# Context of a causal gate: scanned before the product instead of behind it, and multiplied for even tokens only

## The chip, the cores and the metric

The kernel runs on one core of a Trainium2 chip. A core has TensorE (PE: matrix products into PSUM), VectorE (DVE), ScalarE (ACT), GpSimd (POOL) and SyncE (SP), which here starts all the transfers. Each engine works through its own instructions in order, and they meet by semaphores. The metric is the time of one execution on the device, in microseconds, as the median of several runs.

## The reference

There are 32 sequences of 256 tokens with 256 channels. A first block is attention with f as key and value, and adds to x. A second block takes that sum (x2 in the kernel) through causal averages along the tokens, and adds to it again:

```python
def causal_ema(b, tau_raw):
    alpha = jnp.exp(-jax.nn.softplus(tau_raw))
    # h[t] = alpha * h[t-1] + b[t]
...
ctx = causal_ema(x, tau_ctx)
gate_in = jnp.concatenate([x, ctx], axis=-1)
wg = jax.nn.sigmoid(jnp.einsum('btc,ec->bte', gate_in, Wg) + bg)
gated = x * wg
h1 = jax.nn.gelu(jnp.einsum('btc,hc->bth', x, Wn1) + bn1, approximate=False)
mod = 0.5 + jax.nn.sigmoid(jnp.einsum('bth,dh->btd', h1, cond_256) + condB_bn2)
traces = [causal_ema(gated * mod[..., d], tau[d]) for d in range(32)]   # 32 decays
temporal = sum_d(traces[d] * softmax(blend)[d])
gate = jax.nn.sigmoid(temporal @ Wtemp.T + btemp)
soma = jax.nn.gelu(x @ Wsoma.T + bsoma, approximate=False)
out = (soma * gate) @ Wout.T             # then layer norm with gamma and beta, and + x
```

The change touches the gate `wg`: its input is x and the context `ctx` of the same token, and `Wg` has a half for each.

## The kernel before

The sequences are worked on in 16 pairs (NB = 2), 512 tokens to a pair (N), channels in two tiles of 128 (CT). Matrix products of 32-bit precision are made of three passes in the fp32r type: a tensor is split into a high part and the rest (x2h and x2l, WH and WL), and `thrice` (L915 to L917) adds high x high, low x high and high x low.

The program is a software pipeline. Stage s does the attention of pair s + 1 and its way up to the gate, the near and far parts of the 32 causal averages of pair s, and the output of pair s - 1. Stages -1 (`first`) and 0 (`second`) are the prologue, stages 1 to 14 are steady (12 in a loop, 2 behind it), and `last` and `final` are the epilogue. For each engine a function `steady` lists the calls of a stage in the order in which that engine does them; the lists of prologue and epilogue are written out in the same way. No planner runs when the kernel is built: the order is in the text.

In a stage, for the next pair: `scores` and its row minimum `least`, `exps`, `turn_prob` (transposes), the product `attend`, `residual` (x2), `turn_x2` (x2 with channels on partitions, in the PSUM tile attP), `x2_high`, `x2_whole` and `x2_low`. From there two branches: `hidden`, `hidden_shift`, `hidden_sum`, `hidden_gelu`, `hidden_high`, `hidden_low`, `mods`, `mods_tanh`, `keep_mods`, `mods_high`, `mods_low` and `turn_mods` make the 32 modulations of a token, and the gate goes through tailP: `gate_sums` (TensorE), `context` (VectorE, L1750), `gate_tanh` (ScalarE, L748), `gate` (VectorE, L1758, into gT).

The context is not computed by itself. The causal average is linear, so the kernel scans the product:

```python
for k in range(CT):
    thrice(tailP[:, e, :], blocks(Wg, CT + k, e), both(x2h, x2l, k), k == 0, False)
for k in range(CT):
    ins = thrice(tailP[:, e, :], blocks(Wg, k, e), both(before_h, before_l, k), False, k == CT - 1)
```

The weights are prepared once (`gate_weights`: the second half becomes the sum of both, the first is multiplied by -alpha), `before_h` is x2h shifted by a token through a padding of two zeros, and the scan of the sums h[t] = alpha h[t-1] + sum[t] gives the gate's argument.

The averages of pair s follow in `near_unit` 0 to 23 (TensorE into nearP0 and nearP1 in turn, VectorE multiplies by gT into one of five prod buffers, GpSimd adds them up in `add` 1 to 15) and in `turn_gated`, `states`, `weigh_states`, `far`. For pair s - 1 there are `sum_far`, `temporal`, `output`, `squares`, `scale_output` and `finish`, which use tailP before the gate does. GpSimd also subtracts the bias from the next x (`next_queries`), makes the low part of the next keys (`next_keys_low`), and `leaving` and `residual_beta`. The tables `early`, `late` and `carry` for `far` are copied once by `far_rows` on VectorE.

## Time and profile before

| | |
|---|---|
| runs | 641.39 us median of 3 (641.2 to 642.74) |
| profiled execution | 638.04 us, its span 636.1 us |
| granted TensorE clock over the span | 0.994 |
| TensorE busy | 619.9 us (97%), 3692 instructions |
| VectorE busy | 557.9 us (88%), 1084 instructions |
| GpSimd busy | 456.7 us (72%), 333 instructions |
| ScalarE busy | 344.4 us (54%), 738 instructions |
| traffic | 48.02 MB, 75 GB/s |

Matmuls overlap: one begins while the ones before it still drain, so the durations of single matmuls add up to more than the time they take together. The share of busy time is an average over prologue, steady part and epilogue. In the chain that ended last each piece is the time until the next piece of the chain begins.

### The profile page before, as it was taken

The page shows a single profiled execution, that of the slowest core. Times are in us where ns is not written, and L with a number is a line of the kernel's source. Part 1 is how long each engine was busy: PE and PEld are TensorE (multiplying, and loading weights), DVE is VectorE, ACT ScalarE, POOL GpSimd, SP SyncE. Part 2 cuts the span into 40 slices and gives each one's busy share as a digit, 9 for nine tenths or more (in the row PEclk, how much of TensorE's full clock was granted, in tenths as well). Part 3 has the DMA queues.
Part 4 walks back from the last instruction along what each step waited for, and adds up shares of the span by engine and source line. Part 5 has one row for each costly group of instructions (what it writes and reads, how often), then busy time and mean ns, then how long its engine had stood idle before and what let it go on. Part 6 is the DMA issues. An engine that isn't in the chain of part 4 may idle for free.

```text
span 636.1 us, 12042 instructions
## 1 busy us (share of the span) xinstructions
PE 619.9 (97%) x3692; PEld 548.6 (86%) x3692; DVE 557.9 (88%) x1084; ACT 344.4 (54%) x738; POOL 456.7 (72%) x333
## 2 busy tenths in 40 slices
PE   8898899999999999999999999999999999999995
PEld 6686798898989989898898989889898988889894
DVE  6899689898989989898997989899898989989987
ACT  5862364656546464654647465464745646464324
POOL 2438768859497795949769594976959597695881
PEclk9999899999999999999999999999999999999999
DMA  8610040314123030401313041121313113100001
GB/s 275 224 48 0 1 150 34 116 54 129 33 73 108 33 115 33 148 33 66 104 44 115 33 144 37 60 92 63 115 33 121 60 41 108 67 1 2 33 1 68
DMA packets 14928, 48.02 MB, mean 75 GB/s; under 512 B 1938, under 2 KB 2104, under 8 KB 14904
## 3 DMA queue, kind: packets, MB, share of 16 engines
q1 hardware_dynamic: 14904, 47.73, 22.3%
q8 instruction: 12, 0.20, 0.1%
q14 instruction: 12, 0.10, 0.0%
HBM read 39.30 MB, written 8.42 MB: 75 GB/s over the span
## 4 chain that ended last, share of the span: by engine, by line
PE 87%; DVE 6%; DMA 3%; issue 1%; POOL 1%; ACT 1%; SPq 0%; POOLq 0%; DVEq 0%; ACTq 0%
PE nearP L949 13%; PE tailP L915 11%; PE tailP L917 11%; PE tailP L916 11%; PE recP L1062 8%; PE attP L974 8%; PE attP L926 5%; PE recP L1120 3%; PE attP L915 2%; PE attP L916 2%; PE attP L917 2%; PE recP L926 2%; PE recP L1119 2%; PE recP L1123 2%; PE recP L1121 2%
## 5 line engine op out<-in xcount | busy, mean ns | idle before, releaser
L372 POOL TENSOR_TENSOR acc<-acc,prod 128x960 f32<-128x960 f32 (+14 forms) x240 | 293.3, 1222 | 71.0 <-DVE prod L1529 58.0
L1529 DVE TENSOR_TENSOR prod<-nearP,gT 128x384 f32<-128x384 f32 (+10 forms) x351 | 173.3, 513 | 13.6 <-PE nearP L949 12.1
L949 PE MATMUL nearP<-ms,near 128*128 128x256 f32 (+4 forms) x512 | 149.3, 364 | 2.4 <-DVE prod L1529 2.4
L949 PEld LDWEIGHTS nearP<-ms,near 128*128 128x128 f32 x512 | 88.9, 191 | 15.7 <-issue 3.3
L915 PE MATMUL tailP<-x2h,WH 128*128 128x512 f32 x192 | 77.2, 402 | 0.0
L917 PE MATMUL tailP<-x2l,WH 128*128 128x512 f32 x192 | 76.0, 396 | 0.0
L916 PE MATMUL tailP<-x2h,WL 128*128 128x512 f32 x192 | 75.9, 395 | 0.0
L1062 PE MATMUL recP<-gn,lv 128*128 128x256 f32 x256 | 63.6, 379 | 0.1
L379 POOL TENSOR_TENSOR rstd<-varE,negHalf 128x4 f32<-128x4 f32 x15 | 15.3, 1018 | 67.2 <-ACT varE L691 67.2
L974 PE MATMUL attP<-kT,xT 128*128 128x256 f32 x240 | 59.3, 392 | 2.5 <-DVE WL L1488 2.1
L974 PEld LDWEIGHTS attP<-kT,xT 128*128 128x128 f32 x240 | 45.6, 195 | 9.8 <-issue 2.3
L1062 PEld LDWEIGHTS recP<-gn,lv 128*128 128x128 f32 x256 | 46.8, 189 | 4.9 <-DVE Hw L1674 0.6
L422 POOL TENSOR_TENSOR lv<-mN,leave 128x1024 f32<-128x1024 f32 x16 | 38.0, 2376 | 13.2 <-ACT mN L738 13.2
L355 POOL TENSOR_TENSOR knl<-kn,knh 128x1024 fp32r<-128x1024 f32 x16 | 37.8, 2362 | 9.3 <-ACT knh L550 9.3
L566 ACT ACTIVATE prob<-attP,negmax 128x256 f32<-128x256 f32 x60 | 27.9, 469 | 30.3 <-DVE negmax L1599 30.2
L1599 DVE TENSOR_REDUCE negmax<-attP 128x2 f32<-128x512 f32 x30 | 20.6, 686 | 26.6 <-PE attP L974 26.6
L1674 DVE TENSOR_TENSOR Hw<-recP,wrep 128x512 f32<-128x512 f32 x64 | 43.7, 682 | 0.1
L917 PEld LDWEIGHTS tailP<-x2l,WH 128*128 128x128 f32 x192 | 36.1, 188 | 8.7
L1750 DVE TENSOR_TENSOR_SCAN tailP<-alphaX,tailP 128x256 f32<-128x256 f32 x64 | 40.7, 681 | 3.0 <-PE tailP L917 2.5
L916 PEld LDWEIGHTS tailP<-x2h,WL 128*128 128x128 f32 x192 | 36.2, 189 | 7.3
L915 PEld LDWEIGHTS tailP<-x2h,WH 128*128 128x128 f32 x192 | 36.2, 188 | 6.7
L349 POOL TENSOR_TENSOR xT<-bias,xT 128x1024 f32<-128x1024 f32 x15 | 36.1, 2404 | 7.0 <-DMA bias<-bias_rows 7.0
(200 smaller groups left out, 1581.7 us busy)
## 6 DMA issues: line engine op xcount, KB each, us to landing
xT<-in_x_chn SPq DMA_DIRECT2D x16, 512.0 KB, 3.4
kT<-in_f_chn SPq DMA_DIRECT2D x16, 512.0 KB, 5.3
kn<-in_f_pos SPq DMA_DIRECT2D x16, 512.0 KB, 3.3
xn<-in_x_pos SPq DMA_DIRECT2D x16, 512.0 KB, 3.4
out<-y SPq DMA_DIRECT2D x15, 512.0 KB, 2.7
bias<-bias_rows SPq DMA_DIRECT2D x15, 256.0 KB, 4.5
prod<-in_weights SPq DMA_DIRECT2D x1, 640.0 KB, 6.8
acc<-in_weights SPq DMA_DIRECT2D x1, 512.0 KB, 6.6
```

The costliest lines, as they stand in the source:

```text
L372: pool.tensor_tensor(d, d, src, ALU.add).then_inc(near_pool, 1)
L422: pool.tensor_tensor(lv[:, :, :, :], mN[:, :, :].unsqueeze(2).to_broadcast(each), leave[:, :, :].unsqueeze(1).to_broadcast(each), ALU.mult ...
L915: pe.matmul(dst, l[0], r[0], start=first, stop=False)
L916: pe.matmul(dst, l[1], r[0], start=False, stop=False)
L917: return pe.matmul(dst, l[0], r[1], start=False, stop=last)
L926: ins = pe.transpose(dst[:, i * P:(i + 1) * P], src_of(i), ident[:, :])
L949: ins = pe.matmul(p[:, at:at + CHN * k], near[:, j, t * P:(t + 1) * P], ms[:, pr, :].rearrange("p (c k) -> p c k", k=CH)[:, :, 0:k], start ...
L974: ins = pe.matmul(scoreP[:, b, t * S:(t + 1) * S], qT[:, k, b, t * P:(t + 1) * P], kT[:, k, b, :], start=(k == 0), stop=(k == CT - 1))
L1062: ins = pe.matmul(recP[:, k, (m % 2) * D:(m % 2 + 1) * D], lv[:, b * ST + m * REP // CS, at:at + REP, :].rearrange("p c n -> p (c n)"), gn ...
L1529: dve.tensor_tensor(dst, src, gv, ALU.mult).then_inc(near_dv, 1)
L1674: dve.tensor_tensor(Hw[:, 2 * k:2 * k + 2, b, :], recP[:, k, :].rearrange("p (m d) -> p m d", d=D), wrep[:, :].unsqueeze(1).to_broadcast([ ...
L1750: dve.tensor_tensor_scan(v, alphaX[:, 0:1].to_broadcast([P, S]), v, 0.0, ALU.mult, ALU.add).then_inc(scan_dv, 1)
```

## The change

The context is now scanned for itself: `context` runs on x2 in attP, before any product. ScalarE and VectorE split it into ctxh and ctxl (`context_high`, `context_low`), for even tokens alone. `context_product` multiplies these 256 tokens of a pair by the context half of Wg, into the bank attP[:, 1]. `context_put` copies the result into the even half of tailP, and times alpha into the odd half, because the context of an odd token is alpha times that of the even token before it plus the odd token itself. `gate_sums` adds to that the products of x2: even tokens by the x half of Wg, odd tokens by the sum of both halves (Wa, 512 new columns of WH and WL). So that each half lies together, x2h, x2l, hs and the gate's columns of tailP hold the tokens by parity: all even ones, then all odd ones. `x2_high`, `x2_low`, `soma_gelu`, `hidden_high`, `hidden_low` and `gate` read or write by parity (`by_parity`, `parity`); gT, x2T and soma stay in the order of tokens. The padding is gone. `output` marks only the first product into a bank as the one that starts.

All orders of all engines are written anew. Three places follow, first before, then after; the first two are of stage 13, which is written out and has the order of the loop.

On TensorE, the end of the first half of the gate, mods (hs, Wn2), near units, and the beginning of the second half of the gate (tailP from x2h).

```order
L915 MATMUL tailP<-x2h,WH 128x512
L916 MATMUL tailP<-x2h,WL 128x512
L917 MATMUL tailP<-x2l,WH 128x512
L1134 MATMUL attP<-hs,Wn2h 128x512 [waits hsl_dv]
L1135 MATMUL attP<-hs,Wn2l 128x512
L949 MATMUL nearP0<-ms,near 128x256 [waits near_dv]
L949 MATMUL nearP0<-ms,near 128x256
L949 MATMUL nearP1<-ms,near 128x256 [waits near_dv]
L949 MATMUL nearP1<-ms,near 128x256
L915 MATMUL tailP<-x2h,WH 128x512 [waits y_dv]
L916 MATMUL tailP<-x2h,WL 128x512
L917 MATMUL tailP<-x2l,WH 128x512
```

Now, from the last pass of the context product (ctxl is the low part of the context) to the beginning of the gate's first half:

```order
L964 MATMUL attP<-ctxl,WH 128x256
L996 MATMUL nearP1<-ms,near 128x256 [waits near_dv]
L996 MATMUL nearP1<-ms,near 128x256
L996 MATMUL nearP0<-ms,near 128x256 [waits near_dv]
L996 MATMUL nearP0<-ms,near 128x256
L1184 MATMUL attP<-hs,Wn2h 128x512 [waits hsl_dv]
L1185 MATMUL attP<-hs,Wn2l 128x512
L996 MATMUL nearP1<-ms,near 128x256 [waits near_dv]
L996 MATMUL nearP1<-ms,near 128x256
L1211 MATMUL tailP<-x2h,WH 128x256 [waits put_sb]
L1211 MATMUL tailP<-x2h,WL 128x256
L1211 MATMUL tailP<-x2l,WH 128x256
```

The gate's passes have 256 columns and wait for context_put (put_sb) where they waited for finish (y_dv). mods stands ahead of both halves of the gate, and the context product and two near units stand ahead of mods.

On VectorE, from the last weigh_states (Hw) over the output's scale and finish (gamma_beta, y), hidden_sum (hidden2) and hidden_low (hs) to the scans (alphaX, tailP):

```order
L1674 TENSOR_TENSOR Hw<-recP,wrep 128x2x256 [waits st_ps]
L1691 TENSOR_TENSOR tailP<-tailP,gamma_beta 128x512 [waits sq_act]
L1705 SCALAR_TENSOR_TENSOR y<-tailP,rstd,x2b 128x256 [waits y_out0,scaled_dv,x2b_pool,rstd_pool]
L1705 SCALAR_TENSOR_TENSOR y<-tailP,rstd,x2b 128x256
L1741 TENSOR_TENSOR attP<-attP,hidden2 64x512 [waits h2_sb]
L1529 TENSOR_TENSOR prod<-nearP0,gT 128x2x192 [waits near_pool,near_ps]
L1691 TENSOR_TENSOR tailP<-tailP,gamma_beta 128x512 [waits sq_act]
L1529 TENSOR_TENSOR prod<-nearP1,gT 128x2x160 [waits near_pool,near_ps]
L1732 TENSOR_TENSOR hs<-attP,hs 64x512 [waits hsh_sb]
L1705 SCALAR_TENSOR_TENSOR y<-tailP,rstd,x2b 128x256 [waits scaled_dv]
L1705 SCALAR_TENSOR_TENSOR y<-tailP,rstd,x2b 128x256
L1750 SCALAR_TENSOR_TENSOR tailP<-alphaX,tailP 128x256 [waits g_ps]
```

Now, with the scans of the second half (alphaX, attP), which follow the low part of x2 (x2l), and the low part of the context (ctxl):

```order
L1591 TENSOR_TENSOR prod<-nearP0,gT 128x288 [waits near_pool,near_ps]
L1744 TENSOR_TENSOR x2l<-attP,x2h 128x512 [waits x2T_sb]
L1820 TENSOR_TENSOR ctxl<-attP,ctxh 128x256 [waits ctxh_sb]
L1812 SCALAR_TENSOR_TENSOR attP<-alphaX,attP 128x256 [waits x2l_dv]
L1812 SCALAR_TENSOR_TENSOR attP<-alphaX,attP 128x256
L1753 TENSOR_TENSOR tailP<-tailP,gamma_beta 128x512 [waits sq_act]
L1820 TENSOR_TENSOR ctxl<-attP,ctxh 128x256 [waits ctxh_sb]
L1591 TENSOR_TENSOR prod<-nearP1,gT 128x288 [waits near_pool,near_ps]
L1803 TENSOR_TENSOR attP<-attP,hidden2 64x512 [waits h2_sb]
L1591 TENSOR_TENSOR prod<-nearP0,gT 128x2x256 [waits near_pool,near_ps]
L1767 SCALAR_TENSOR_TENSOR y<-tailP,rstd,x2b 128x256 [waits y_out0,scaled_dv,x2b_pool,rstd_pool]
```

The scans stand between x2_low and scale_output, and context_low of each half behind a scan, all ahead of hidden_sum. Before, the scans stood behind hidden_low, and waited for the gate's sums (g_ps).

On VectorE, in the prologue: the copies of far_rows (early, late from y), before in the second stage between near products and hidden_low:

```order
L1674 TENSOR_TENSOR Hw<-recP,wrep 128x2x256 [waits st_ps]
L1460 COPY early<-y 32x16 x2
L1462 COPY late<-y 32x16
L1460 COPY early<-y 32x16
L1462 COPY late<-y 32x16
L1460 COPY early<-y 32x16
L1462 COPY late<-y 32x16
L1463 COPY late<-y 32x128
L1529 TENSOR_TENSOR prod<-nearP1,gT 128x288 [waits near_pool,near_ps]
L1732 TENSOR_TENSOR hs<-attP,hs 64x512 [waits hsh_sb]
```

Now ahead of the first row minimum (negmax), in the opening part:

```order
L1463 COPY gn<-tailP 32x256 [waits c_bias_ps]
L1523 COPY early<-y 32x16 x2
L1525 COPY late<-y 32x16
L1523 COPY early<-y 32x16
L1525 COPY late<-y 32x16
L1523 COPY early<-y 32x16
L1525 COPY late<-y 32x16
L1526 COPY late<-y 32x128
L1661 TENSOR_REDUCE negmax<-attP 128x2 [waits score_ps]
L1532 TENSOR_TENSOR prod<-prod 128x512 [waits w_in0]
```

All eight copies moved from the second stage to the opening. On GpSimd `next_queries` moved from behind add(9) to behind add(1), and `next_keys_low` from behind add(12) to behind `leaving`.

The core of the diff (the lists of calls of the other engines, semaphores and names are left out):

```diff
-        PAD = 2
-        x2hP, x2lP = sb("x2h", [P, CT, NB, PAD + S], F32R), sb("x2l", [P, CT, NB, PAD + S], F32R)
...
+        x2h, x2l = sb("x2h", [P, CT, 2, NB, S // 2], F32R), sb("x2l", [P, CT, 2, NB, S // 2], F32R)
+        ctxh, ctxl = (sb(n, [P, CT, NB, S // 2], F32R) for n in ("ctxh", "ctxl"))
...
+        def by_parity(v):
+            return v.rearrange("p (b i q) -> p q b i", b=NB, q=2)
+        def parity(v):
+            return v.rearrange("p (q b i) -> p q b i", b=NB, q=2)
...
-                    act.activation(soma[:, pr, t, :], tailP[:, t, :], ACT.Gelu,
+                    act.activation(by_parity(soma[:, pr, t, :]), parity(tailP[:, t, :]), ACT.Gelu,
...
-                    act.copy(x2h[:, t], attP[:, t, :].rearrange("p (b s) -> p b s", s=S))
+                    act.copy(x2h[:, t], by_parity(attP[:, t, :]))
...
+                def context_high(k):
+                    need(act, scan_dv, (s + 1) * 4 + (k + 1) * NB)
+                    need(act, cx_ps, (s + 1) * 2)
+                    act.copy(ctxh[:, k], attP[:, k, :].rearrange("p (b i q) -> p b i q", b=NB, q=2)[:, :, :, 0])\
+                       .then_inc(ctxh_sb, 1)
+                def context_put(e):
+                    need(act, cx_ps, (s + 2) * 2)
...
+                        need(act, y_dv, (s - 1) * 4 + 2 * e + 2)
...
+                    c = attP[:, 1, e * S:(e + 1) * S]
+                    act.copy(tailP[:, e, 0:S], c)
+                    act.activation(tailP[:, e, S:], c, ACT.Copy, scale=alphaX[:, 0:1]).then_inc(put_sb, 1)
...
+                    need(pe, ctxl_dv, (s + 1) * 2 + 1)          # in hidden
...
+                def context_product(e):
+                    need(pe, ctxl_dv, (s + 2) * 2)
                     for k in range(CT):
-                        thrice(tailP[:, e, :], blocks(Wg, CT + k, e), both(x2h, x2l, k), k == 0, False)
-                    for k in range(CT):
-                        ins = thrice(tailP[:, e, :], blocks(Wg, k, e), both(before_h, before_l, k),
-                                     False, k == CT - 1)
+                        ins = thrice(attP[:, 1, e * S:(e + 1) * S], blocks(Wg, CT + k, e), (ctxh[:, k], ctxl[:, k]),
+                                     k == 0, k == CT - 1)
+                    ins.then_inc(cx_ps, 1)
+                def gate_sums(e):
+                    need(pe, put_sb, (s + 1) * 2 + e + 1)
+                    for q, w in enumerate((Wg, Wa)):
+                        for k in range(CT):
+                            h, l = x2h[:, k, q], x2l[:, k, q]
+                            at = blocks(w, k, e)
+                            for v, x in zip((at[0], at[1], at[0]), (h, h, l)):
+                                ins = pe.matmul(tailP[:, e, q * S:(q + 1) * S], v, x, start=False,
+                                                stop=(k == CT - 1 and x is l), skip_group_check=True)
...
-                    dve.tensor_tensor(x2l[:, k], attP[:, k, :].rearrange("p (b s) -> p b s", s=S),
+                    dve.tensor_tensor(x2l[:, k], by_parity(attP[:, k, :]),
...
-                        v = tailP[:, t, b * S:(b + 1) * S]
+                        v = attP[:, k, b * S:(b + 1) * S]
                         dve.tensor_tensor_scan(v, alphaX[:, 0:1].to_broadcast([P, S]), v, 0.0,
...
+                def context_low(k):
+                    need(dve, ctxh_sb, (s + 1) * 2 + k + 1)
+                    dve.tensor_tensor(ctxl[:, k], attP[:, k, :].rearrange("p (b i q) -> p b i q", b=NB, q=2)[:, :, :, 0],
+                                      ctxh[:, k].bitcast(F32), ALU.subtract).then_inc(ctxl_dv, 1)
...
-                    dve.scalar_tensor_tensor(out=gT[:, pa, t, :], in0=tailP[:, t, :], scalar=1.0,
-                                             in1=x2T[:, t].rearrange("p b s -> p (b s)"),
+                    g = gT[:, pa, t, :].rearrange("p (b i q) -> p b i q", b=NB, q=2)
+                    dve.scalar_tensor_tensor(out=g, in0=tailP[:, t, :].rearrange("p (q b i) -> p b i q", q=2, b=NB),
+                                             scalar=1.0, in1=x2T[:, t].rearrange("p b (i q) -> p b i q", q=2),
...
-                dve.tensor_tensor(wg[:, 1, :], wg[:, 1, :], wg[:, 0, :], ALU.add).then_inc(c_wg, 1)
-                dve.wait_ge(c_wg, 1)
-                dve.tensor_scalar(wg[:, 0, :], wg[:, 0, :], alphaX[:, 0:1], -1.0, ALU.mult, ALU.mult)\
-                   .then_inc(c_wg, 1)
+                dve.tensor_tensor(both_x, wg[:, 1, :], wg[:, 0, :], ALU.add).then_inc(c_wg, 1)
...
                 t.add(1)
+                t.next_queries()
                 t.add(2)
```

## Rows read from the trace of the kernel before

**Rows 1.** The chain that ended last: start us, us, what; scores at three stages' starts

```profile
73.02 1.99 PE attP L974 x8
...
110.60 1.80 PE attP L974 x8
...
559.40 1.79 PE attP L974 x8
```

**Rows 2.** Busy us by stretch: us, PE, PEld, DVE, ACT, POOL (x), PEclk, DMA, GB/s

```profile
0.00:73.30 73.30, 64.52 (x325) 52.21 (x326) 62.09 (x142) 40.66 (x87) 34.99 (x35) 0.95 0.35 119
...
260.20:297.60 37.40, 37.40 (x227) 33.47 (x227) 33.15 (x64) 20.88 (x45) 28.65 (x21) 1.00 0.23 77
```

**Rows 3.** Who waits for whom, TensorE, 73 to 596 us: total, times, longest

```profile
PE attP L974 <- DVE WL L1488: 2.1, 1, 2.1
```

**Rows 4.** The chain again, attention and the gate's two runs in one stage

```profile
235.95 0.12 PE attP L915
...
237.26 0.12 PE attP L917
...
250.80 0.30 PE tailP L915
...
253.44 0.24 PE tailP L917
...
254.61 0.23 PE tailP L915
...
257.18 0.24 PE tailP L917
```

**Rows 5.** VectorE's forms in one stage: count, busy us, mean ns, idle before

```profile
L1682 DVE TENSOR_TENSOR x2l<-attP,x2h 128x512 fp32r<-128x512 f32 x2 | 1.4, 679 | 0.0
...
L1529 DVE TENSOR_TENSOR prod<-nearP,gT 128x256 f32<-128x256 f32 x1 | 0.4, 406 | 0.0
...
L1529 DVE TENSOR_TENSOR prod<-nearP,gT 128x128 f32<-128x128 f32 x1 | 0.3, 292 | 0.0
L1529 DVE TENSOR_TENSOR prod<-nearP,gT 128x64 f32<-128x64 f32 x1 | 0.2, 246 | 0.0
```

**Rows 6.** ScalarE's forms in the same stage

```profile
L647 ACT ACTIVATE prob<-tailP 128x256 f32<-128x256 f32 x4 | 1.5, 380 | 1.0 <-PE tailP L917 1.0
...
L631 ACT CAST x2h<-attP 128x512 fp32r<-128x512 f32 x2 | 1.2, 596 | 1.0 <-PE attP L926 1.0
```

**Rows 7.** VectorE's waits in the same stage

```profile
DVE negmax L1599 <- PE attP L974: 1.8, 1, 1.8
DVE x2n L1664 <- PE attP L917: 0.9, 2, 0.4
```

**Rows 8.** VectorE's timeline in the prologue: start us, us, instruction

```profile
53.98 3.19 DVE L1460 COPY early<-y 32x16 f32<-32x16 f32 x2
...
57.27 0.17 DVE L1460 COPY early<-y 32x16 f32<-32x16 f32 x1
...
59.21 0.44 DVE L1529 TENSOR_TENSOR prod<-nearP,gT 128x288 f32<-128x288 f32 x1
```

**Rows 9.** GpSimd's timeline, prologue and end; in brackets the idle before

```profile
10.21 2.38 POOL L355 TENSOR_TENSOR knl<-kn,knh 128x1024 fp32r<-128x1024 f32 x1 [8.19 <-ACT knh L550]
...
55.58 3.18 POOL L372 TENSOR_TENSOR acc<-acc,prod 128x704 f32<-128x704 f32 x2
...
605.56 14.03 POOL L372 TENSOR_TENSOR acc<-acc,prod 128x768 f32<-128x768 f32 x12 [0.36 <-DVE prod L1529]
```

**Rows 10.** TensorE's timeline in the prologue

```profile
59.79 0.47 PE L949 MATMUL nearP<-ms,near 128*128 128x256 f32 x2 [1.07 <-DVE prod L1529]
```

**Rows 11.** Busy us by stretch, two microseconds of the prologue

```profile
64.00:66.00 2.00, 2.00 (x11) 2.00 (x10) 1.13 (x2) 0.92 (x2) 1.47 (x2) 0.50 0.00 0
```

**Rows 12.** Weight loads of the attention product, all of the span

```profile
L915 PEld LDWEIGHTS attP<-knh,probTh 128*128 128x128 f32 x120 | 22.7, 189 | 1.2 <-DVE probTl L1614 0.9
```

More of the change, by code:

```diff
@@ L433, in _ @@
             first.next_keys_low()
+            second.next_queries()
             first.residual_beta()
             first.leaving()
+            second.residual_beta()
             second.add(1)
@@ L439, in _ @@
             second.add(4)
-            second.next_queries()
             second.add(5)
@@ L767, in _ @@
             first.prob_high(1)
-            weights_high(1)
             weights_high(0)
             near_high(range(0, 4))
+            weights_high(1)
             near_high(range(4, 8))
             first.next_keys_high()
-            near_high(range(8, 12))
             first.x2_high(0)
             first.x2_whole(0)
+            near_high(range(8, 12))
             first.x2_high(1)
             first.x2_whole(1)
+            first.context_high(0)
             second.exps(0)
+            second.exps(1)
@@ L779, in _ @@
+            first.context_high(1)
             first.hidden_shift()
-            second.exps(1)
+            second.prob_high(0)
+            second.prob_high(1)
             first.hidden_gelu()
             first.hidden_high()
-            second.prob_high(0)
+            first.context_put(0)
+            near_high(range(12, 16))
+            first.context_put(1)
+            first.mods_tanh()
             first.gate_tanh(0)
-            second.prob_high(1)
-            first.mods_tanh()
+            first.gate_tanh(1)
@@ L787, in _ @@
             first.keep_mods()
-            first.gate_tanh(1)
-            near_high(range(12, 16))
             first.keep_turned_mods()
+            second.soma_gelu(0)
+            second.x2_high(0)
+            second.x2_whole(0)
             second.keep_gated(0)
-            second.x2_high(0)
+            second.x2_high(1)
+            second.x2_whole(1)
             second.keep_gated(1)
-            second.x2_whole(0)
-            second.soma_gelu(0)
-            second.x2_high(1)
+            second.context_high(0)
@@ L797, in _ @@
+            second.context_high(1)
+            second.hidden_shift()
             second.soma_gelu(1)
-            second.x2_whole(1)
-            second.hidden_shift()
+            second.next_keys_high()
+            second.context_put(0)
             second.hidden_gelu()
+            weights_high(2)
             second.hidden_high()
+            second.context_put(1)
+            second.gate_tanh(0)
+            second.gate_tanh(1)
             second.mods_tanh()
             second.keep_mods()
-            weights_high(2)
@@ L1086, in output @@
                         for k in range(CT):
[L1087 to L1088 removed]
+                            for i, (v, w) in enumerate(((tailh, Wo[0]), (tailh, Wo[1]), (taill, Wo[0]))):
+                                ins = pe.matmul(tailP[:, b, t * D:(t + 1) * D], v[:, k, at], w[:, k, :],
+                                                start=(t == 0 and k == 0 and i == 0), stop=(k == CT - 1 and i == 2),
+                                                skip_group_check=True)
                     ins.then_inc(o_ps, 1)
@@ L1192, in _ @@
             first.turn_x2(0)
+            second.scores(0)
             first.turn_x2(1)
-            second.scores(0)
             second.scores(1)
             first.hidden()
-            first.gate_sums(0)
             second.turn_prob(0)
             second.turn_prob(1)
+            first.context_product(0)
+            first.context_product(1)
+            second.attend(0)
+            first.gate_sums(0)
+            first.mods()
             first.gate_sums(1)
-            first.mods()
-            second.attend(0)
             second.attend(1)
@@ L1769, in stages @@
                     residual, weigh_states, x2_low, scale_output, finish, mods_high, mods_low, hidden_low,
-                    hidden_sum, context, gate)
+                    hidden_sum, context, context_low, gate)
             first, second = stages(*phase(-1)), stages(*phase(0))
@@ L1895, in steady @@
+                t.context_low(0)
+                t.context(1)
+                t.scale_output(0)
+                t.context_low(1)
                 t.near_unit(15)
-                t.x2_low(0)
+                t.hidden_sum()
                 t.near_unit(16)
-                t.x2_low(1)
+                t.finish(0)
+                t.hidden_low()
+                t.scale_output(1)
                 t.near_unit(17)
-                t.weigh_states(1, 1)
-                t.scale_output(0)
-                t.finish(0)
```

418 lines of the change are left out of this document (217 added, 201 removed).

## The prediction, made before the changed kernel ran

> **What bounds the kernel now.** I read the busy time by stretch first, then who waits for whom, then the chain, then the forms of instruction with their durations. Of the 636.1 us span, 523.6 are fourteen equal stages of 37.40 us: the first scores matmuls of a stage stand in the chain at 73.02 for the first of them, at 110.60 for the next and, twelve stages later, at 559.40 [rows 1], and (559.40 - 110.60) / 12 = 37.40. In such a stage TensorE is busy for all 37.40 us at full granted clock, VectorE for 33.15, GpSimd for 28.65, ScalarE for 20.88 [rows 2]. A busy share of 100% could still hide waits, so the second view matters: from 73 to 596 us TensorE waits for another engine once, for 2.1 us, and that is at the start of the first of these stages [rows 3]. So in the steady part the chain is TensorE's issue, and what a stage costs is the sum of its matmuls' issue distances. Before it lie 73.0 us of prologue, in which VectorE is busy 62.09 of 73.30 us and TensorE's clock averages 0.95 [rows 2], and behind it 636.1 - 73.0 - 523.6 = 39.5 us of epilogue.
>
> **The gate's matmuls.** The mean duration that the forms show for a matmul is a latency; the chain shows the distance at which matmuls follow one another, and that is what counts. Before, a stage has two runs of 12 passes of 512 columns for the gate. The chain has the last of the first run at 253.44 (0.24 us) after a start at 250.80, and the second run from 254.61 to 257.18 + 0.24 [rows 4]: 2.88 + 2.81 = 5.69 us. After, the context product has 2 x 6 passes and the gate 2 x 12, all of 256 columns. The nearest form is the attention product, 12 passes of fp32r, 256 columns, each with its own weights: 235.95 to 237.26 + 0.12 [rows 4], thus 1.43 us, 0.119 a pass. 36 of these are 4.28 us, and one longer head in each of the runs (0.30 against 0.23 at 250.80) some 0.05. 5.69 - 4.33 = 1.36: TensorE's stage falls to 36.04 us. Its other passes are the same in number and width; where they stand changes no sum.
>
> **What VectorE and ScalarE pay.** The four scans stay four scans of 256 elements, from another bank. New on VectorE are two subtractions of 256 elements in the context's low part; the product form of that size takes 406 ns [rows 5], so at most 0.81 us. 33.15 + 0.81 = 33.96, 2.1 below TensorE's 36.04. New on ScalarE are two context_high and four passes of context_put, 256 elements each: at 380 ns [rows 6] 2.3 us, so 23.2 us of 36, with room. Four kinds of passes there and three on VectorE also change to reading or writing every second element, or to two interleaved halves. At their price of today (x2h 596 ns [rows 6], x2l 679 ns [rows 5]) this costs nothing; the trace does not show a step of two. The nearest row is the last near product, 64 elements each 8 apart in PSUM: 246 ns, where the one with pairs of neighbours, 128 elements, takes 292 [rows 5]. The larger forms grow by about 1.07 ns an element (679 - 406 over 256), so on their line 64 elements would be at 201 ns: 45 ns more, at worst 0.7 ns an element. I take zero, since a fixed part of a short instruction explains 45 ns as well, and keep 0.7 ns for the range.
>
> **Do the waits fit?** I laid one stage out by adding durations in each engine's new order, from its first near unit at 0. The new chain inside a stage is x2 transposed, scanned, split in high and low, multiplied, put into the gate's bank, completed there. TensorE would reach turn_x2 at 18.4 us (the residual ends near 17.9), hidden at 25.9 (context_low of the first half near 25.0), the context product at 29.1 (second half near 27.2), mods at 31.0 (hidden_low near 30.5), the gate's first half at 31.7 (context_put near 31.6) and its second half at 33.6, where context_put stands behind finish on VectorE (near 32.5) and keep_mods on ScalarE and ends near 33.9. That is a wait of 0.3 us, with two near units and turn_mods behind it on TensorE. VectorE waits in that layout some 1.5 to 2 us a stage: for the high part of prob, for attention, for the states and for context_high, which stands behind squares on ScalarE. Before, its longest waits were 1.8 for the scores and 0.9 for attention [rows 7]; the first mostly goes, since two near units and a sum now stand ahead of the row minimum. So the cover of 2.1 us is nearly used up: the stage comes to 36.04 at the least; I take 36.3, and 14 x (37.40 - 36.3) = 15.4 us. GpSimd now takes next_queries after its first addition and must wait there for the next xT and bias, near 11 to 13 us of a stage by my layout; its 28.65 us of work and the wait for the variance still end with VectorE's last near unit, so I cost it at nothing. With that cover gone, the five prod buffers would hold up VectorE.
>
> **Prologue.** In the second stage VectorE copies the far rows between its near units: two of the copies take 3.19 us, and all eight hold up the near products from 53.98 to 59.21 [rows 8]. GpSimd adds all that time, and copies start where its instructions end, as at 55.58 [rows 9]; a copy that waits for nothing takes 0.17 [rows 8]. In the new order they come near 8 us, where GpSimd stands idle until 10.21 [rows 9], and should take 1.4 in all, in time that VectorE spends waiting for the scores. Behind the block TensorE was idle 1.07 us before 59.79 [rows 10], and then had granted clock 0.50, the 1.2 GHz level, in 64 to 66 [rows 11] and as much on either side, about 6 us; at 2.4 GHz these are 3. Gain 5.2 + 3. Against it: the context's serial steps in both prologue stages (scan, high, low, product, put, before the gate's passes), 1.5 to 2.5 us each by the same durations, in place of 24 passes that stood there; together 3.7. Net 4.5 us, with ends at 0 (TensorE falls to half clock elsewhere, since the first stage now leaves it idle longer) and 8.
>
> **Epilogue.** GpSimd's last twelve additions, 14.03 us from 605.56 [rows 9], set the end, and they are unchanged. Behind them finish of the last pair but one now precedes scale_rows, and the order of halves changes: 0.8 us lost, ends -0.5 and 2.
>
> **Sum.** -15.4 - 4.5 + 0.8 = -19.1 us against the profiled execution's 638.04 us: 618.9. The runs' median is 641.39, 3.35 above it; I take the same difference from it: 622.3, rounded to 622.
>
> **Rivals.** (1) A step of two costs VectorE. x2_low and gate (two of 512 each) and context_low (two of 256) are 2,560 elements a stage; at 0.7 ns, 1.8 us. VectorE then has 35.8 us of work and with 1.5 us of waits it, not TensorE, sets the stage at 37.2: 14 x 0.2 = 2.8, and with the ends of the program 635. The Trainium skill (Advanced Engine Details and Errata, Memory Cachelines) says that PSUM is read in lines of two fp32 values and that two consecutive elements should be neighbours for best throughput; by that rule these passes slow down. No row here shows a step of two, and the 45 ns of the 64-element form fit it as well as they fit a fixed part.
> (2) Slower: the same passes at twice their time. x2_low, gate and hidden_low, five of 0.53 us (512 x 1.03 ns), and context_low's 0.54, add 3.2; 33.96 + 3.2 + 1.5 = 38.7 a stage, 14 x 1.3 = 18 more and 656. It decides from the point where these passes together cost over 1.9 us extra. Against it stands that the 64-element row is not near twice its line.
> (3) Half-width passes cost their weight load: a load shows 0.189 us [rows 12], 36 of them would be 6.8, above the 5.69 removed: stage 38.5, 653. The attention row speaks plainly against it, since it has a load for each pass too.
> (4) The waits grow: ScalarE's context_high and context_put each come one instruction later than in my layout, VectorE and TensorE lose another 0.8 us: stage 37.1, gain 4.2 + 3.7, 633.
> (5) Everything hides: stage 36.05, prologue 8 less, 641.4 - 18.9 - 8 + 0.5 = 615.
>
> **How the numbers follow.** Forecast 0.54, with its own range 617 to 627; (5) 0.13; (4) 0.12; (1) 0.12; (2) 0.07; (3) 0.02. The range from 614 to 636 takes in all but (2), (3) and the edges. A measurement of this kernel can tell about 0.3%, 1.9 us, from no change. (1) and (4) hold most of what could fall within that, 0.05; slower is (2), (3) and a little of (1) and (4): 0.10; faster 0.85.
>
> **What would show it.** In the new profile: the distance of scores between stages (36.3); 256-column gate passes at 0.119 us in the chain; x2l near 680 ns and the low context near 400, or longer (rivals 1, 2); VectorE near 34 us busy of a stage; TensorE's waits in a stage on ScalarE's copies into tailP under 0.5 us; the far rows' copies short and no half clock near 64 us. I am wrong if VectorE's share in a stage comes to 97% or more with TensorE waiting for it, or if the steady part gives back less than 8 us.

## The result and the profile after

The changed kernel takes 624.54 us (median of 4 runs, 624.43 to 624.72), the kernel before 641.3 (640.62 to 642.74): a ratio of 0.9736, 95% interval 0.9719 to 0.9753. It is faster by 16.8 us; 622 with a range of 614 to 636 was predicted, a gain of 19.4.

The chain that ended last in the profile after (start us, us, what), scores of three stages, and in one stage what stands around the gate's two runs:

```profile
72.21 1.73 PE attP L1021 x8
...
108.70 1.73 PE attP L1021 x8
...
281.10 0.46 DVE prod L1591
...
285.01 0.64 DVE prod L1591
...
285.69 0.50 PE nearP L996 x2
286.19 1.40 PE tailP L1211 x12
...
288.05 1.40 PE tailP L1211 x12
...
546.42 1.73 PE attP L1021 x8
```

Against [rows 1], a stage is (546.42 - 108.70) / 12 = 36.48 us instead of 37.40. The gate's runs of 12 narrow passes take 1.40 us each, 0.117 a pass, where a run of wide ones took 2.8 [rows 4]. And for 4.6 us, from 281.10 to 285.69, the chain is VectorE's: TensorE's near unit at 285.69 had to wait for the product before it. It lost some 0.28 us by that (an estimate: the last pass of mods, 512 columns at 0.23 us, began at 285.18 in the timeline).

Busy time by stretch, with the columns of [rows 2]: two pieces of the prologue, one stage, and the last 10 us of that stage.

```profile
28.00:32.00 4.00, 0.51 (x2) 0.40 (x2) 4.00 (x9) 1.99 (x8) 0.00 (x0) 0.86 0.73 214
32.00:36.00 4.00, 4.00 (x16) 3.29 (x16) 3.82 (x9) 2.34 (x6) 1.87 (x1) 0.50 0.41 153
...
254.60:291.07 36.47, 36.35 (x239) 33.03 (x239) 33.85 (x66) 23.04 (x50) 28.82 (x21) 1.00 0.21 79
...
281.10:291.10 10.00, 9.88 (x77) 9.20 (x76) 9.75 (x21) 5.91 (x12) 7.36 (x9) 1.00 0.13 52
```

VectorE has 33.85 us of work in a stage and ScalarE 23.04. Nearly all of VectorE's idle time lies before 281; in the last 10 us it has 0.25.

The forms in one stage (count, busy us, mean ns, idle before):

```profile
L1744 DVE TENSOR_TENSOR x2l<-attP,x2h 128x512 fp32r<-128x512 f32 x2 | 1.4, 682 | 0.0
...
L1820 DVE TENSOR_TENSOR ctxl<-attP,ctxh 128x256 fp32r<-128x256 f32 x2 | 0.8, 420 | 0.0
...
L591 ACT ACTIVATE soma<-tailP,cols 128x512 f32<-128x512 f32 x2 | 1.5, 743 | 0.0
...
L640 ACT CAST x2h<-attP 128x512 fp32r<-128x512 f32 x2 | 1.2, 586 | 3.8 <-PE attP L973 3.8
```

x2l and x2h now read PSUM by parity and take what they took in order (679 and 596 [rows 5, 6]); the low context reads every second element and takes 420. soma, which ScalarE now writes with a step of two, takes 743 where it took 690 before.

The timeline of the prologue (start us, us, instruction, in brackets the idle before and what ended it), VectorE's and GpSimd's lines, and one of TensorE with its longest wait of the whole span:

```profile
7.95 0.17 DVE L1523 COPY early<-y 32x16 f32<-32x16 f32 x1
...
18.92 2.84 DVE L1541 TENSOR_SCALAR acc<-acc,woMean 128x256 f32<-128x256 f32 x2
...
23.45 2.48 DVE L1548 TENSOR_TENSOR WL<-prod,WH 128x512 fp32r<-128x512 f32 x1
25.86 1.48 DVE L1550 TENSOR_TENSOR WL<-prod,WH 128x1280 fp32r<-128x1280 f32 x1
...
18.95 2.40 POOL L357 TENSOR_TENSOR xT<-bias,xT 128x1024 f32<-128x1024 f32 x1 [6.52 <-DMA bias<-bias_rows]
23.03 2.35 POOL L363 TENSOR_TENSOR knl<-kn,knh 128x1024 fp32r<-128x1024 f32 x1 [1.69 <-ACT knh L559]
...
31.63 1.19 PE L1153 MATMUL attP<-x2h,WH 128*128 128x512 f32 x2 [3.49 <-DVE ctxl L1820]
```

The far rows' copies are short now (3.19 us for two before [rows 8]). But TensorE waits 3.49 us for the low context before hidden, at 31.63, and then has half its clock (0.50, the 1.2 GHz level) in 32 to 36, as it had before in 64 to 66 [rows 11]. VectorE is busy all that time, and two of its entries, 2.84 and 2.48 us, are long: each runs beside a GpSimd pass of 1024 columns and ends 0.4 to 0.6 us behind it.

**Where the 16.8 us are.** In the two profiles the span falls by 636.1 - 622.9 = 13.2: steady part 14 x (37.40 - 36.48) = 12.9; prologue 1.3 (the first near units of the steady part at 71.75, half a microsecond ahead of the scores, against 73.02); epilogue 1.0 lost. The other 3.5 are what lies between the profiles and the medians: the profiled execution of the kernel before took 638.04 us, 3.3 under its median, that of the changed kernel 624.72, 0.2 above its own. The kernel before varies ahead of its steady part (last run below).

### The profile page after: what moved, and what is told of

It reads as the page before. It is cut to its first block, busy times and chain, and to the rows that moved or that the text cites. A ratio compares the mean times of both kernels' runs of the same rounds, so it can differ in the third digit from the quotient of the medians.

```text
span 622.9 us, 12617 instructions
## 1 busy us (share of the span) xinstructions
PE 602.2 (97%) x3884; PEld 541.0 (87%) x3884; DVE 570.3 (92%) x1116; ACT 379.2 (61%) x835; POOL 458.3 (74%) x331
## 4 chain that ended last, share of the span: by engine, by line
PE 79%; DVE 14%; issue 3%; ACT 1%; POOL 1%; DVEq 0%; DMA 0%; SPq 0%; POOLq 0%; ACTq 0%
PE nearP L996 12%; PE recP L1109 9%; PE attP L1021 8%; PE tailP L1211 7%; PE tailP L1135 6%; PE attP L973 5%; PE tailP L962 5%; PE tailP L963 5%; PE tailP L964 5%; DVE prod L1591 5%; PE attP L962 2%; PE recP L973 2%; PE attP L964 2%; PE attP L963 2%; DVE y L1767 2%
## 5 line engine op out<-in xcount | busy, mean ns | idle before, releaser
L996 PEld LDWEIGHTS nearP<-ms,near 128*128 128x128 f32 x512 | 84.2, 189 | 23.7 <-DVE prod L1591 10.8
L640 ACT CAST x2h<-attP 128x512 fp32r<-128x512 f32 x32 | 18.8, 587 | 56.9 <-PE attP L973 56.9
L1812 DVE TENSOR_TENSOR_SCAN attP<-alphaX,attP 128x256 f32<-128x256 f32 x64 | 40.5, 679 | 0.0
L415 POOL TENSOR_TENSOR x2b<-x2n,gamma_beta 128x1024 f32<-128x1024 f32 x16 | 38.5, 2404 | 0.0
L621 ACT CAST tailh<-recP 128x512 fp32r<-128x512 f32 x30 | 17.5, 585 | 32.8 <-DVE recP L1686 32.8
L1211 PE MATMUL tailP<-x2h,WH 128*128 128x256 f32 x128 | 35.9, 280 | 0.3 <-ACT tailP L731 0.2
L1211 PE MATMUL tailP<-x2l,WH 128*128 128x256 f32 x128 | 35.7, 279 | 0.0
L1211 PE MATMUL tailP<-x2h,WL 128*128 128x256 f32 x128 | 35.7, 279 | 0.0
L613 ACT ACTIVATE tailP<-tailP,cols 128x512 f32<-128x512 f32 x30 | 19.9, 662 | 26.0 <-PE tailP L964 26.0
L1135 PE MATMUL tailP<-WH,tailh 128*128 128x256 f32 x120 | 34.9, 291 | 0.0
```

The lines of the kernel that those rows point to most:

```text
L996: ins = pe.matmul(p[:, at:at + CHN * k], near[:, j, t * P:(t + 1) * P], ms[:, pr, :].rearrange("p (c k) -> p c k", k=CH)[:, :, 0:k], start ...
L1135: ins = pe.matmul(tailP[:, b, t * D:(t + 1) * D], v[:, k, at], w[:, k, :], start=(t == 0 and k == 0 and i == 0), stop=(k == CT - 1 and i = ...
L1211: ins = pe.matmul(tailP[:, e, q * S:(q + 1) * S], v, x, start=False, stop=(k == CT - 1 and x is l), skip_group_check=True)
```

## The experiments

Beside these runs the kernel before had medians from 639.9 to 640.7 us, beside the changed kernel 641.3; so up to some 1.4 us between one of these runs and the changed kernel's 624.54 may not be the edit's.

**The order alone.** The new form put into the old orders of three engines:

```diff
 t.x2_low(0)
+t.context(0)
 t.near_unit(16)
 t.x2_low(1)
+t.context_low(0)
+t.context(1)
 t.near_unit(17)
```

> The parity form and the context product of even tokens put into the orders of the kernel before, on TensorE, VectorE and ScalarE, with the new steps inserted behind the steps that feed them (prologue and steady stage; GpSimd's order and the last stages are the changed kernel's). Theory (arithmetic decides: TensorE's columns are the bound and slack covers the new chain): stage 36.3 to 36.7, time 626 to 633. Rival (the order is needed: scan, high part, low part, product, copies and gate sums are serial, and TensorE waits for them in the old places): stage 37.0 to 38.5, time 633 to 655.

Measured: 686.79 us, ratio 1.0763 (1.0716 to 1.081). The rival held, and even its numbers were too kind. The chain of old_order:

```profile
123.05 1.80 PE attP L1021 x8
...
269.20 1.23 DVE attP L1812 x2
...
271.45 0.41 DVE ctxl L1820
...
275.53 0.70 DVE hs L1794
...
278.52 0.46 ACT tailP L731
279.02 1.67 PE tailP L1211 x12
...
604.25 1.79 PE attP L1021 x8
```

A stage is (604.25 - 123.05) / 12 = 40.10 us. From 265.4 to the gate's run at 279.02 TensorE has 0.75 us of the chain (mods): x2's low part, scans, low context, hidden, copies follow one another, and TensorE's work that could cover them is done. In the new order the output's two runs, far's two and two near units stand between the turned x2 and the context product. So the form costs 2.7 us a stage in these places of the old order, and the new order gives back 3.6; of the 46.9 us that the run loses, 38 lie in its fourteen stages. GpSimd keeps the new order there and waits 3.8 us a stage for the variance, but of the steady stages only the last two have it in the chain. Another placing in the old order was not tried.

**What bounds a stage.** Three runs: 8 of 24 gate passes left out, the low context subtracted twice, and near unit 17 moved ahead of what it seemed to wait for.

```diff
-for v, x in zip((at[0], at[1], at[0]), (h, h, l)):
+for v, x in ((at[0], h), (at[0], l)):
```

> Changed kernel without the gate's products of x2's high part with the low parts of the weights: 8 of the 24 passes of 256 columns in a stage are left out (the gate loses that part of its precision), 8 x 0.117 = 0.94 us of TensorE; no other engine's work changes. Prediction's step (TensorE's columns are the bound in the steady stage): stage 35.5 to 35.65 instead of 36.48, time 610.5 to 613. Rival (with 36.48 the chain of x2, scan, context and gate, or VectorE with 33.85 us of work, has become the bound): stage 36.0 to 36.4, time 618 to 624.

Measured: 622.51 us, 2.0 under the changed kernel; a stage is (544.34 - 72.19) / 13 = 36.32, 0.16 less for 0.94 us of work less. The rival held. The chain of this run at the end of a stage, and its busy time there:

```profile
72.19 1.73 PE attP L1021 x8
...
280.30 0.46 DVE prod L1591
...
289.03 0.29 DVE prod L1591
...
289.37 0.73 PE nearP L996 x2
...
544.34 1.73 PE attP L1021 x8
```

```profile
280.30:290.10 9.80, 9.20 (x69) 8.39 (x68) 9.63 (x21) 5.82 (x12) 7.25 (x8) 1.00 0.13 54
```

VectorE fills 9.63 of these 9.80 us, the chain is VectorE's from 280.30 to 289.37, and TensorE now waits for its last near products before the next stage.

```diff
+dve.tensor_tensor(spare[:, k], even, ctxh[:, k], ALU.subtract)   # even: tokens of attP
 dve.tensor_tensor(ctxl[:, k], even, ctxh[:, k], ALU.subtract).then_inc(ctxl_dv, 1)
```

> Changed kernel with the context's low part subtracted twice (the first time into a spare tile): VectorE gets two passes of 256 columns, 0.81 us by their 0.406 to 0.42 us, more per stage; nothing else changes. Prediction's step (TensorE is the bound, VectorE has 2.5 us of slack in a stage of 36.48): stage 36.45 to 36.65, time 624 to 627. Rival (VectorE is full from the scans to the gate, so what is added there reaches TensorE whole): stage 37.1 to 37.3, time 633 to 636.

Measured: 626.11 us. Its scores, from the chain:

```profile
73.49 1.73 PE attP L1022 x8
...
547.81 1.73 PE attP L1022 x8
```

(547.81 - 73.49) / 13 = 36.49: the stage takes 0.83 us more of VectorE's work, where it has idle time before 281, for 0.01. But the steady part starts 1.3 us later, 73.49 against 72.21: from 11 us on the prologue leaves VectorE hardly any idle time, and TensorE's wait ahead of hidden grows from 3.5 to 4.0 us. The prediction's step held for work at this place; no run adds work to VectorE behind 281.

```diff
 t.far(1)
+t.near_unit(17)
 t.context_product(0)
 t.context_product(1)
-t.near_unit(17)
```

(and on VectorE its product ahead of scale_output(1))

> Changed kernel with one move in the steady stage: near unit 17 goes ahead of the context product on TensorE and ahead of the second output scaling on VectorE. Theory (the 0.44 us by which a stage exceeds the arithmetic's 36.04 is mostly one wait of near unit 19 for unit 17's product): stage 36.15 to 36.25 instead of 36.48, time 620 to 621.5. Rival (the wait only moves to the output's finish and the gate's second run, since VectorE is full there): stage 36.40 to 36.55, time 623.5 to 625.5.

Measured: 624.39 us, no difference. Its chain, and one weight load of the timeline (PEld; in brackets the idle before and what ended it):

```profile
72.66 1.73 PE attP L1021 x8
...
285.93 1.65 PE tailP L1211 x12
...
546.09 1.73 PE attP L1021 x8
```

```profile
285.88 0.19 PEld L1211 LDWEIGHTS tailP<-x2h,WH 128*128 128x128 f32 x1 [0.16 <-ACT tailP L731]
```

The wait before the near unit is gone, and a stage is (546.09 - 72.66) / 13 = 36.42, so 0.06 of 0.44 was gained. The rival's numbers held, but not its reason: VectorE is out of the chain here. The context product now stands 0.4 us later, and the gate's first run waits for ScalarE's copy (`context_put`, L731) behind it: the run takes 1.62 to 1.65 us in nearly every stage instead of 1.40.

**The far rows.** Their copies (eight, where the expectations say seven) put back in the changed kernel, and moved alone in the kernel before (VectorE's orders):

```diff
-far_rows()                    # far_back, from the opening
 second.near_unit(14)
+far_rows()
 second.near_unit(15)
...
-far_rows()                    # far_only, from behind weigh_states(1, 0)
 even_rows()
+far_rows()
 blend_weights()
```

> Changed kernel with the seven copies of the far rows put back into the second stage of the prologue, behind near unit 14. Prediction's term (their block cost 5.2 us of VectorE and 3 us of half clock there): the first steady near unit 5 to 8 us later, time 629.5 to 632.5. Rival (what made them long was GpSimd's traffic at that moment, and with the new order less waits behind them): copies of 0.16 to 0.33 us, 1 to 2 us in all, time 625 to 627.

> Kernel before with one move: the seven copies of the far rows go from the second stage of the prologue into VectorE's idle time of the opening, ahead of the blend. The prediction's term: 5.2 us of VectorE and 3 us of half clock fall away, the first scores of the steady stage start at 65 to 69 us instead of 73.02, time 6 to 8 us under the kernel before. Rival (the copies are long only beside GpSimd's first sums, and the wait ahead of the steady stage is for these sums or for the weights' low parts, which stay): 1 to 3 us under the kernel before.

Measured: far_back 627.39, 2.85 more than the changed kernel; the steady scores start at 75.66, 3.45 later. The copies take 2.2 us (63.52 to 65.72), TensorE waits 1.39 for the product behind them, and its clock stays whole: between the two theories, nearer the rival. far_only 637.99 against 640.3 for the kernel before, ratio 0.997 (0.9938 to 1.0001): 2.3 us, not told apart from nothing. In its profile, of 633.49 us, the steady scores are at 68.55 instead of 73.02 and there is no half clock from 52 to 72 us; ahead of these scores TensorE waits 2.18 us for the weights' low parts, as it did in [rows 3]. That profiled execution is the fastest of its ten, so its 4.5 us are partly chance. So the term of 8.2 us was too large: 2.3 to 2.9 by the times.

**The opening.** First only the order, to bring hidden forward:

```diff
 keep_wrep()
-centred_output()
+weights_low(0)
 first.row_inverse()
 first.residual(0)
 first.residual(1)
-weights_low(0)
```

(with the blend's exponents and weights ahead, the scan ahead of the second maxima, centred_output behind the second probabilities; run opening), then with one wait on GpSimd (run opening_pool):

> Changed kernel with its opening alone reordered: the residual's sums of the first stage no longer stand behind the centring of the output weights, the low parts of the gate's weights are made ahead of them instead of behind, and the exponents of the first blend go ahead of the first keys. Theory (the opening's VectorE line holds TensorE): hidden starts at 27.5 to 28.5 us instead of 31.63, TensorE's idle time of 3.49 us ahead of it shrinks under 1 us, no half clock between 31 and 37 us, the first steady near unit at 66 to 68.5 us instead of 71.7, time 619 to 622. Rival (the second stage of the prologue is bound by VectorE, whose work is the same): hidden earlier but the first steady near unit within 1 us of 71.7, time 623.5 to 625.

> The reordered opening (run opening), and beside it one wait: GpSimd begins the second stage's queries only when VectorE has made the low parts of the first weights. Theory (a VectorE pass with both inputs in SBUF stands nearly still while a GpSimd pass of 1024 columns runs): the subtraction of 1280 columns takes 1.4 to 1.6 us instead of 3.68, the residual starts about 2 us earlier, and the time falls by 1.5 to 3 us from 629.3 to 626 to 628. Rival (it was long for another reason, and the later queries only hold the second scores): subtraction still over 3 us, time 629 to 631.

Measured: opening 629.26 us, 4.7 slower than the changed kernel; both theories fell. Its timeline, VectorE, GpSimd and TensorE:

```profile
9.32 3.42 DVE L1495 TENSOR_SCALAR prod<-prod,blR 128x32 f32<-128x32 f32 x8
...
19.62 3.68 DVE L1550 TENSOR_TENSOR WL<-prod,WH 128x1280 fp32r<-128x1280 f32 x1
...
19.27 2.68 POOL L357 TENSOR_TENSOR xT<-bias,xT 128x1024 f32<-128x1024 f32 x1 [6.71 <-DMA bias<-bias_rows]
...
25.40 0.83 PE L973 MATMUL attP<-ident,x2n 128*128 128x128 f32 x4 [2.52 <-DVE x2n L1726]
```

The subtraction of 1.48 us took 3.68: it ended 1.35 us after GpSimd's pass (21.95), nearly all that it takes alone, so it stood still beside it. The blend's eight passes at 9.32, moved ahead of the maxima and so beside GpSimd's pass from 10.18 to 12.56, took 3.42 us instead of 1.26. TensorE's wait moved to 25.40. opening_pool: 626.36 us, 2.9 less, as its theory said; the same line in its timeline:

```profile
19.82 1.49 DVE L1551 TENSOR_TENSOR WL<-prod,WH 128x1280 fp32r<-128x1280 f32 x1
```

This is still slower than the changed kernel (the blend's passes take 3.40 us here too), as was a version with more moves (opening2; the pieces are parts of one order):

```diff
+second.least(0)               # behind context_low(0), and least(1) behind context(1)
 first.context(1)
...
+pool.wait_ge(w_low[0], 1)
 first.next_queries()
```

> Changed kernel with another opening: both score maxima ahead of the gate's sum and the blend, the first weights' low parts ahead of the residual with GpSimd's queries waiting for them, the scan of the first half ahead of the second stage's maxima, the centring of the output weights behind the second stage's probabilities. Theory (the idle time of 3.49 us ahead of hidden and the half clock behind it are what the prologue lost): hidden at 27.5 to 28.8 us instead of 31.63, clock 1.00 from 24 to 48 us, first steady near unit 3 to 6 us earlier than 71.7, time 618.5 to 621.5. Rival (VectorE's sum of work up to the steady stage binds, whatever stands first): hidden earlier, but the first steady near unit within 1 us of 71.7, time 623.5 to 625.5.

Measured: 626.56 us. Hidden came at 30.32, but VectorE was busy for only 1.37 us of 24 to 28 and 2.47 of 32 to 36, waiting for x2 and the context's high part, and centred_output now stood in the full stretch behind. Neither range held, since the steady scores came 2.0 us later than in the changed kernel (74.24). The rival's point explains why nothing was gained: in the changed kernel VectorE is busy for 24.35 of the 25 us from 11 to 36, so moving work of its own gains little. What can go is the time in which GpSimd holds it up. opening3 keeps most of the order and does that:

```diff
-first.least(0) gate_weights() first.least(1)
+first.least(0) mods_weights() first.least(1) gate_weights()
...
 centred_output()
+both_low()          # low part of the gate's summed weights, out of weights_low(0)
...
+pool.wait_ge(c_wlow, 1)
 first.next_queries()
+pool.wait_ge(w_low[0], 1)
 first.next_keys_low()
```

> Changed kernel with VectorE's passes on SBUF alone taken out of the way of GpSimd's passes of 1024 columns in the opening, and its order otherwise kept: both maxima ahead of the gate's sum; the low part of the gate's summed weights split off and put behind the centring of the output weights; GpSimd's second queries wait for it, its second keys for the other low parts. Theory (VectorE has no idle time from 11 to 72 us, and 5 us of its busy time there are passes that GpSimd stretched): centring's two passes 0.62 us instead of 2.84, the 512-column low part 0.69 instead of 2.48, hidden at 28 to 28.8 us instead of 31.63, the first steady near unit at 67.5 to 69 us instead of 71.7, time 620.5 to 622.5. Rival (GpSimd's passes, now later, stretch other VectorE passes by as much, or hold the second scores): time 624 to 626.5.

> The opening of opening3 and the steady stage of near17 together. Theory (both act, in different stretches): 0.5 to 1 us under opening3. Rival (near17's 0.06 us a stage is within what executions differ by): the same as opening3 within 0.4 us.

(best3 has near17's diff beside this one.)

Measured: opening3 622.26 us, best3 620.42 (620.0 to 620.99), ratio to before 0.9678 (0.9653 to 0.9703), so 4.1 us under the changed kernel, which was not timed beside it. The timeline of opening3, and its busy time by stretch:

```profile
20.49 0.62 DVE L1543 TENSOR_SCALAR acc<-acc,woMean 128x256 f32<-128x256 f32 x2
21.02 0.68 DVE L1549 TENSOR_TENSOR WL<-prod,WH 128x512 fp32r<-128x512 f32 x1
...
30.26 0.70 PE L1155 MATMUL attP<-x2h,WH 128*128 128x512 f32 x2 [1.70 <-DVE ctxl L1825]
```

```profile
32.00:36.00 4.00, 2.94 (x23) 2.53 (x22) 4.00 (x10) 3.91 (x7) 1.47 (x1) 1.00 0.63 202
```

The centring is 0.62 instead of 2.84, the low part 0.68 instead of 2.48, and the clock stays at 1.00 (in 28 to 32 too). The time lies in the range of the theory, though the run also moves `mods_weights` and the gate's sum, and their share is not measured. Hidden is 1.4 us earlier (30.26), less than the 3 expected, since the second maximum came at 14.32, 1.4 later than in the profile after, behind scores that wait for inputs; the steady scores start at 69.86 instead of 72.21. best3's stages are 36.42 like near17's, opening3's 36.49 like the changed kernel's; the 1.84 us between them are more than the theory's 0.5 to 1, and 14 x 0.07 is 1 us of them. The rest is ahead of the steady part (scores at 69.00 and 69.86) in the same code: opening3's first scores waited 0.87 us for an input's DMA and began at 7.35 instead of 6.87, which explains half of it; the other half stays open.

**The kernel before, once more.**

> The kernel before, profiled once more: its executions lie in two groups, about 635 to 638.5 and 639.9 to 641.4 us, and the first profile (638.04) was of the lower group. Theory A (they differ in the prologue): stages 37.40 us as in the first profile, the first steady scores later than 73.02 us by as much as the time is above 638.04. Theory B (a wait that comes in all stages in some executions): stage 0.2 us longer, the start the same. An execution of the lower group leaves it open.

Measured: 640.0 us. The beginning of hidden in the first profile, then in this one with two VectorE passes ahead of it, its chain, and its busy time by stretch:

```profile
27.55 0.70 PE L1103 MATMUL attP<-x2h,WH 128*128 128x512 f32 x2 [1.46 <-DVE x2l L1682]
```

```profile
20.18 2.29 DVE L1491 CAST WH<-WL 128x128 fp32r<-128x128 f32 x1
...
25.26 2.67 DVE L1481 TENSOR_SCALAR acc<-acc,woMean 128x256 f32<-128x256 f32 x2
...
30.94 0.70 PE L1103 MATMUL attP<-x2h,WH 128*128 128x512 f32 x2 [2.29 <-DVE x2l L1682]
```

```profile
73.47 3.37 PE attP L974 x8
...
112.67 1.80 PE attP L974 x8
...
561.48 1.80 PE attP L974 x8
```

```profile
64.00:68.00 4.00, 3.32 (x25) 2.92 (x25) 3.97 (x8) 3.39 (x5) 2.80 (x3) 1.00 0.00 0
...
72.00:76.00 4.00, 2.52 (x7) 2.06 (x8) 1.52 (x2) 1.11 (x1) 3.86 (x4) 0.74 0.02 4
```

Theory A holds in part: stages stay (561.48 - 112.67) / 12 = 37.40, and the loss lies ahead of the steady part. It begins in the opening: the two passes took 0.23 and 0.61 us in the first profile, here they run beside GpSimd's passes, and hidden starts 3.4 us later. From there this execution makes up nearly all of it: its clock is 1.00 where the first profile's is 0.50 (62 to 68), and its scores start only 0.45 us later. Then the half clock falls behind the wait for the weights' low parts (2.02 us before 73.47), on the first scores: 3.37 us for eight instead of 1.99 [rows 1]. From these scores to the next are 39.20 us. The steady part is 2.1 us behind the first profile. The changed kernel has no such wait there, and its four runs lie within 0.3 us.

## Why the prediction was right, and where its sizes were off

**The gate's matmuls: right.** 36 passes at 0.117 instead of 0.119. The passes' price, which rival 3 doubted, is the attention row's.

**VectorE and ScalarE: right.** 33.85 us (33.96 forecast) and 23.04 (23.2). Passes that read PSUM with a step of two cost nothing: x2l 682 ns, x2h 586. The Trainium skill (Advanced Engine Details and Errata, Memory Cachelines) wants pairs of neighbours from PSUM; for these forms no run here shows a price, and rivals 1 and 2, which rested on one, are out. Two of ScalarE's passes did get longer, those that write SBUF with a step of two: soma 743 ns for 690, and hidden's high part 623 for 581, 0.15 us a stage on an engine with room. (hs is written in the order of tokens; the section on the change lists it among the tensors by parity.)

**The stage: mis-sized.** "36.04 at the least; I take 36.3" became 36.48, 2.5 us over 14 stages. The 0.26 of waits was 0.44, and the layout named the wrong one: the gate's second half does not wait for context_put (no such wait in a stage), the near units wait for VectorE, for some 0.28 us. Where the rest goes is open. The step that failed is the one under it, that the cover of VectorE can be counted over a whole stage: 2.4 of its 2.6 us of idle time lie before 281, and in the last 10 us there is 0.25. pe_less shows what that does: with 0.94 us less on TensorE, VectorE holds the end of the stage and 0.16 is gained. near17 shows that this wait is not alone: without it, context_put holds up the gate's first run. That less work for VectorE behind 281 would shorten the stage was not tried. Rival 4 had the direction, but its 37.1 is far too long; its cause, late copies by ScalarE, shows in near17 only, at 0.25 us a stage.

**The prologue: mis-sized.** 4.5 forecast; 1.3 against the profile of before, 3.3 against the execution of 640.0 us. The step that failed is the far rows' 5.2 us: it charged VectorE's whole block to the chain, although TensorE was idle for only 1.07 us behind it [rows 10]. far_back gives 2.85. From hidden to the first steady scores the kernel before takes 45.5 us in the first profile, 42.5 in before_look (no half clock in this stretch), and far_only 39.9 (28.67 to 68.55): by this estimate from single executions the copies are worth 2.7 us, and the 3 us that the forecast gave the clock fit the first profile. But a half clock returned at 32 to 36, behind hidden's wait: the end at 0 had named this. The serial steps' 3.7 stood for durations of undisturbed passes; what made hidden late was also GpSimd holding up VectorE on work that the new order had moved beside it, and opening3, made against that, starts the steady part 2.35 us earlier. No step had counted this.

**The epilogue: right**, 1.0 lost for 0.8. **The sum:** -19.1 forecast, -13.2 between the two profiles. That it ended 2.5 us from the median is partly luck: the profiled execution took 624.72 us where 618.9 were forecast, and the constant 3.35 us between profile and runs, which the sum carried over, is not there in the changed kernel (its profile lies 0.2 above its median). The two misses have opposite signs. In rival 2 an element costs 1.03 ns where the prediction had found 1.07; nothing hangs on it.

## What to carry to other kernels

Count an engine's slack in the stretch where the chain needs it, not over a stage: leave one engine's work out and double the other's, and see which the stage answers to; where you double it decides what you see. When a cheaper form lengthens a chain of small steps, price the order with it; here the form in the old order lost 7.6% and the new order made it a gain of 2.6%. In an opening where VectorE never idles, look for passes on SBUF alone, other than reductions, beside long GpSimd passes before you reorder its work.

## What was not expected of the hardware

In these runs VectorE's subtractions, scalings and casts with no operand in PSUM stand still while a GpSimd pass of 1024 columns runs: a subtraction of 1280 columns 3.68 us beside one and 1.49 without (opening, opening_pool), the centring's two passes of 256 columns 2.84 and 0.62, a subtraction of 512 columns 2.48 and 0.68 (after, opening3). A pass that reads PSUM does not: the residual's four took 1.66 us beside such a GpSimd pass (opening, from 23.68) as with little beside it (after, from 21.88). Nor does a reduction on SBUF: the centring's own, of 512 columns, took 0.67 us beside one (before, from 20.88) and 0.68 without (after, from 18.00). The Trainium skill (SBUF — State Buffer, Who interferes with whom) says that the two engines share a pair of ports and that the first to take it keeps it for its whole instruction; the ends of these passes, 0.4 to 1.4 us behind GpSimd's, agree. So does the kernel before, where the order depends on the execution: a cast of 128 columns took 0.23 us from 19.09, ahead of a GpSimd pass that began at 19.60 (first profile), and 2.29 us from 20.18, behind one that began at 19.20 (before_look). GpSimd's pass was the longer for it, too, 3.19 us instead of 2.36: it had begun beside a VectorE pass that ended at 20.15.

ScalarE's passes of 512 columns that write SBUF with a step of two took 40 to 55 ns more than in order (soma 743 and 690, hidden's high part 623 and 581), while VectorE's, hidden's low part, took the same (686 and 685).
